# Context sums on VectorE, norms placed between the context's value products, a two-pass router projection, and one product ahead of a mask

## The edit

The four token sums of each context group move from GpSimd to VectorE, to the beginning of the group's value products. The statistics and norms of tiles 0 and 1 move from the jobs into the value products of group 1 and to just behind them. ScalarE's splits of the next context group's pieces move behind its bank copies in group 0's jobs, and in group 1 one piece goes ahead of the weights' splits. The router's first projection holds high parts and low parts of c1 in different columns of one stationary block, and so takes two passes for each chunk where it took three. At the end of the feed-forward jobs, p4 goes ahead of a mask.

```diff
@@ FeedForward.__init__, high_constants, low_constants
-        self.c1_s = n.at(-8192, "c1_s", [P, 2, KC, P], F32R)
+        self.c1_s = n.at(-8192, "c1_s", [P, KC, P], F32R)
-            self.nc.scalar.activation(self.c1_s[:, 0], self.c1_raw[:], ACT.Copy).then_inc(self.c_high, 1)
+            self.nc.scalar.activation(self.c1_s[:], self.c1_raw[:], ACT.Copy).then_inc(self.c_high, 1)
-            self.nc.vector.tensor_tensor(self.c1_s[:, 1], self.c1_raw[:], self.c1_s[:, 0],
-                                         ALU.subtract).then_inc(self.c_low, 1)
+            raw, to = [part.rearrange("p c (r s k) -> p (c r) s k", s=2, k=RANK)[:, :, 1]
+                       for part in (self.c1_raw[:], self.c1_s[:])]
+            self.nc.vector.tensor_tensor(to, raw, to, ALU.subtract).then_inc(self.c_low, 1)
@@ project_t
-            last = three_passes(self.nc, self.piece_bank(T)[:], [self.c1_s[:, s, c] for s in range(2)],
-                                [x[:, s, c % 2] for s in range(2)], c == 0, c == KC - 1)
+            for s in range(2):
+                last = self.nc.tensor.matmul(self.piece_bank(T)[:], self.c1_s[:, c], x[:, s, c % 2],
+                                             start=c + s == 0, stop=c + s == KC)
@@ gpsimd
-            pr.weight_sums(pool, 0)
-            for which in range(4):
-                pr.token_sum(nc.gpsimd, 0, which)
-            pr.weight_sums(pool, 1)
+            for job in range(2):
+                pr.weight_sums(pool, job)
-                    if 7 in (*pieces_of(job)[0], *pieces_of(job)[1]):
+                    if e > 0 and 7 in (*pieces_of(job)[0], *pieces_of(job)[1]):
                         for which in range(4):
                             pr.token_sum(nc.gpsimd, e + 1, which)
@@ scalar
-                    if e == 1 and v == 3:
-                        pr.root(act, 1)
+                    if e == 1 and v in (3, 6):
+                        pr.root(act, v // 6)
...
+                    ahead = 1 if e == 1 else 0
+                    for i in pieces_of(job)[0][:ahead]:
+                        token_piece(e + 1, i)
                     pr.high_w1(act, job + 1)
                     pr.high_w2(act, job + 1)
...
-                    if job in (1, pr.FIRST_JOB[2] + 2, pr.FIRST_JOB[2] + 4):
-                        pr.root(act, {1: 0}.get(job, 2 + (job - pr.FIRST_JOB[2] - 2) // 2))
-                    for i in pieces_of(job)[0]:
-                        token_piece(e + 1, i)
+                    if job - pr.FIRST_JOB[2] in (2, 4):
+                        pr.root(act, 1 + (job - pr.FIRST_JOB[2]) // 2)
+
+                    if e > 0:
+                        for i in pieces_of(job)[0][ahead:]:
+                            token_piece(e + 1, i)
...
                     pr.copy_u2(act, job)
-                    for i in pieces_of(job)[1]:
+                    for i in pieces_of(job)[1 if e > 0 else 0]:
                         token_piece(e + 1, i)
...
                     pr.copy_u3(act, job)
+                    if e == 0:
+                        for i in pieces_of(job)[1]:
+                            token_piece(e + 1, i)
@@ vector
-                    if e == 1:
-                        if v == 1:
-                            for r in range(TC):
-                                pr.statistics(dve, 1, r)
-                        if v == 2:
-                            pr.variance(dve, 1)
-                        if v == 3:
-                            pr.invert(dve, 1)
-                            for r in range(TC):
-                                pr.normalize(dve, 1, r)
                     if v == 0 and e > 0:
                         pr.add_c12(dve, pr.FIRST_JOB[e] - 1)
+                    if v == 0 and e < 2:
+                        for which in range(4):
+                            pr.token_sum(nc.vector, e, which)
+                    if e == 1:
+                        if v == 3:
+                            pr.invert(dve, 0)
+                            for r in range(TC):
+                                pr.normalize(dve, 0, r)
+                        if v in (1, 3):
+                            for r in range(TC):
+                                pr.statistics(dve, v // 2, r)
+                            pr.variance(dve, v // 2)
...
                 pr.low_sums(dve, e, 3)
+                if e == 1:
+                    pr.invert(dve, 1)
+                    for r in range(TC):
+                        pr.normalize(dve, 1, r)
...
-                    if job == 0 or at_job in (1, 3):
-                        tile = 0 if job == 0 else 2 + at_job // 2
+                    if at_job in (1, 3):
+                        tile = 2 + at_job // 2
...
-                    if job == 1 or at_job in (2, 4):
-                        tile = 0 if job == 1 else 1 + at_job // 2
+                    if at_job in (2, 4):
+                        tile = 1 + at_job // 2
@@ tensor, end of the feed-forward jobs
                 ff.score(pe, *scores_of_job(last)[2])
+                ff.p4(pe, last)
                 ff.mask(pe, 2 * NI * p + 2)
-                ff.p4(pe, last)
                 ff.p3(pe, last)
@@ kernel (host layout of c1 and c2: eight blocks of RANK columns where there were four, each followed by unused ones)
-    for r in range(P // RANK_STEP):
-        at = slice(r * RANK_STEP, r * RANK_STEP + RANK)
+    for r in range(P // RANK):
+        at = slice(r * RANK, (r + 1) * RANK)
```

## What the kernel has to compute

```python
x = x + xattn(layernorm(x), ctx)     # x and ctx: 32 x 64 x 512, fp32
x = x + ffn(layernorm(x))

def xattn(latents, context):         # 32 query heads, 4 key/value heads of 128
    hidden = concatenate([context, latents], axis=1)
    q, k, v = latents @ Wq, hidden @ Wk, hidden @ Wv
    return softmax(q @ k.T / sqrt(128)) @ v @ Wo

def ffn(xf):                         # INTER 1792, blocks of 32, RANK 16
    inter = xf @ c1_w.T @ c2_w.T     # the router: one winner in each block of 32
    idx = argmax(inter.reshape(-1, 56, 32), -1) + arange(0, 1792, 32)
    return relu(einsum('bkm,bm->bk', w1[idx], xf)) @ w2t[idx]
```

## Where the time went without the edit

| what | value |
|---|---|
| time, median of 3 runs | 1473.69 us (1464.35 to 1473.73) |
| the profiled execution | 1473.24 us, span 1471.4 us |
| TensorE (PE) busy | 1447.2 us, 98% of the span, 7300 matmuls |
| VectorE / ScalarE / GpSimd busy | 922.5 / 814.5 / 494.1 us |
| TensorE in the chain that ended last | 94% |
| TensorE waiting for the copied winners (`ff_chosenT`) before a mask, L1365 | 2.0 us, 2 times |
| TensorE waiting for low parts of context sums (`pr_odd`, L289) | 1.0 us, once |
| VectorE sum of 1024 fp32 a partition, L289, median | 1227 ns |
| GpSimd sum of 1024 fp32 a partition, L236, median | 2401 ns |

### Profiler output for the unedited kernel

The page is one execution under the profiler, slowest core; times in us unless marked ns, Lnnn a source line. Parts: engine busy times, 40 slices in busy tenths (PEclk is TensorE's granted clock), DMA queues, the critical chain, the costliest instruction groups (busy, mean ns, idle before and its releaser), DMA issues.

```text
span 1471.4 us, 22409 instructions
## 1 busy us (share of the span) xinstructions
PE 1447.2 (98%) x7300; PEld 1197.3 (81%) x7300; DVE 922.5 (63%) x1651; ACT 814.5 (55%) x2073; POOL 494.1 (34%) x454
## 2 busy tenths in 40 slices
PE   7799999999999999999999999999999999999999
PEld 6678888888888888888888888888887877778776
DVE  6743634425646566667666666677668778777763
ACT  5364455434446566666666666666665344743442
POOL 5753343604333133333333333333334222121310
PEclk9899999999999999999999999999999999999999
DMA  7335444435653455445444445455422466335542
GB/s 258 120 109 198 175 147 169 160 127 189 229 200 129 172 186 150 161 141 172 139 165 131 157 140 172 151 186 158 129 87 100 151 213 197 128 108 184 182 149 94
DMA packets 105969, 232.29 MB, mean 158 GB/s; under 512 B 9600, under 2 KB 25984, under 8 KB 105344
## 3 DMA queue, kind: packets, MB, share of 16 engines
q1 hardware_dynamic: 104704, 225.61, 46.2%
q10 hardware_dynamic: 1152, 5.24, 0.9%
HBM read 157.42 MB, written 73.40 MB: 157 GB/s over the span
## 4 chain that ended last, share of the span: by engine, by line
PE 94%; DVE 2%; POOL 1%; DMA 1%; ACT 1%; issue 1%; SPq 0%; ACTq 0%; DVEq 0%; POOLq 0%
PE bank L74 27%; PE bank L76 26%; PE bank L75 26%; PE bank L884 8%; PE bank L896 4%; PE bank L1345 1%; PE bank L1365 1%; PE bank L1356 1%; POOL pr_xf L236 1%; DMA pr_wraw<-w_pairs 1%; PE bank L1324 0%; PE bank L620 0%; DVE pr_x_in L326 0%; SPq L506 0%; DVE ff_x L326 0%
## 5 line engine op out<-in xcount | busy, mean ns | idle before, releaser
L759 POOL TENSOR_TENSOR at_wo_s<-at_wo_raw,at_wo_s 128x512 fp32r<-128x512 f32 x128 | 165.4, 1293 | 426.7 <-ACT at_wo_s L804 426.7
L787 ACT ACTIVATE at_e<-bank,at_negmax 128x128 f32<-128x128 f32 x512 | 181.5, 367 | 168.4 <-DVE at_negmax L838 168.3
L74 PE MATMUL bank<-at_wo_s,at_o 128*128 128x512 f32 x512 | 221.7, 433 | 0.2 <-DVE at_o L830 0.2
L76 PE MATMUL bank<-at_wo_s,at_o 128*128 128x512 f32 x512 | 201.9, 394 | 0.0
L75 PE MATMUL bank<-at_wo_s,at_o 128*128 128x512 f32 x512 | 200.4, 391 | 0.0
L347 DVE SCALAR_TENSOR_TENSOR pr_qo<-bank,pr_qo 128x512 f32<-128x512 f32 x120 | 82.5, 687 | 176.6 <-PE bank L76 95.5
L268 ACT ACTIVATE pr_qo<-bank 128x512 f32<-128x512 f32 x160 | 95.6, 598 | 173.2 <-PE bank L76 171.7
L74 PE MATMUL bank<-pr_odd,pr_wop 128*128 128x512 f32 x400 | 158.8, 397 | 3.7 <-ACT pr_qo L268 2.6
L76 PE MATMUL bank<-pr_odd,pr_wop 128*128 128x512 f32 x400 | 156.2, 391 | 0.0
L75 PE MATMUL bank<-pr_odd,pr_wop 128*128 128x512 f32 x400 | 155.9, 390 | 0.0
L830 DVE TENSOR_TENSOR at_o<-bank,at_o 128x512 fp32r<-128x512 f32 x128 | 88.5, 691 | 87.8 <-ACT at_o L778 87.8
(11 more groups left out here) (153 smaller groups left out, 3388.2 us busy)
## 6 DMA issues: line engine op xcount, KB each, us to landing
q_d<-pr_qo SPq DMA_DIRECT2D x64, 512.0 KB, 2.6
at_q<-q_d SPq DMA_DIRECT2D x64, 512.0 KB, 3.5
at_wo_raw<-wo SPq DMA_DIRECT2D x128, 256.0 KB, 2.7
pr_wraw<-w_pairs SPq DMA_DIRECT2D x40, 512.0 KB, 3.5
h_d<-ff_ho SPq DMA_DIRECT2D x28, 512.0 KB, 2.6
ff_hid<-h_d SPq DMA_DIRECT2D x56, 256.0 KB, 3.0
v_d<-pr_vo SPq DMA_DIRECT2D x32, 256.0 KB, 2.0
k_d<-pr_qo SPq DMA_DIRECT2D x16, 512.0 KB, 2.9
```

The source lines that it names most:

```text
L74: nc.tensor.matmul(out, sh, mh, start=start, stop=False, skip_group_check=read_between)
L76: return nc.tensor.matmul(out, sl, mh, start=False, stop=stop, skip_group_check=read_between)
L759: self.nc.gpsimd.tensor_tensor(to[:, 1], self.wo_raw[:, number % 2], to[:, 0], ALU.subtract).then_inc(self.wo_low, 1)
L787: last = self.nc.scalar.activation(self.e[:, i], self.s_ps[:, i * KEYS:(i + 1) * KEYS], ACT.Exp, bias=self.negmax[:, i:i + 1], accum_out=s ...
```

## A guess before measuring

TensorE, busy for 98% of the span, was taken to bound the kernel. Savings of 5.5 + 2.6 + 1.2 + 1.7 + 2.8 + 3.5 + 1.0 = 18.3 us gave 1455.4 us; predicted 1455.5 us, range 1449.5 to 1463.5 us.

## Measured

New time over old: 0.9923, so faster.

| | before | after |
|---|---|---|
| median (range), 7 runs each | 1465.32 us (1463.47 to 1473.85) | 1457.29 us (1456.26 to 1457.65) |
| profiled execution, span | 1471.4 us | 1455.1 us |

The ratio of the means is 0.9923, with a 95% interval of 0.9895 to 0.9951: faster, by 0.8%. Against the lower four of the seven runs of before alone (median 1464.66 us) the gain is 7.4 us, 0.5%. The times of before lie in two groups, four runs from 1463.47 to 1465.32 us and three from 1473.69 to 1473.85 us; the trace that was read ahead of the prediction is one of the longer group. Over all 51 timed runs of before in this study 15 were of the longer group. The times after form one group, and each of these runs has a mean granted clock of 1.000; the longer runs of before have 0.996 or 0.997 where it was recorded.

What follows compares the result with a forecast made beforehand.

Steps and rivals of the forecast that it cites:

- 5.5 us for a bank addition behind four norms: TensorE's largest wait, for a VectorE addition behind four normalizations of 7.87 us; moving the norms among value products should remove 5.5 us.
- 1.7 and 2.8 us for lower clock: Time lost in windows with clock 0.83 and 0.66 after the two longer waits; it should come back without the waits.
- 2.6 us for a ScalarE copy: TensorE's wait for a copy behind weight splits that waited for GpSimd; with the weight sum some 10 us earlier, 2.6 us go.
- 1.2 us for a transposed piece: TensorE's wait for a transposed piece; it should go, 1.2 us, with the piece put ahead.
- 4.5 us for the router and the mask: Feed-forward part: 3.5 us from router matmuls dropped, 1.0 us from p4 ahead of the mask.
- 3.5 us for 16 passes fewer: The router drops 16 of its 48 matmuls, at 0.22 us each 3.5 us, all on TensorE.
- The product ahead of the mask: p4 ahead of the mask: half of a 2.0 us wait goes, 1.0 us; p4 still waits for its ScalarE copy.
- The rival of a loss: Context sums meet GpSimd's weight sums, 2.8 us each; eight, 22.5 us, become TensorE waits: about 1478 us, called unlikely.

## Afterwards

### Why the prediction was right, and where its sum went wrong

The kernel was forecast at 1455.5 us and took 1457.29 us. It became faster by 0.8%, less than the 1.2% that the forecast meant, because the time of before was not what one trace said. Of the outcomes, a gain of over 1% had been given 0.68; what came, within 1%, had 0.30.

**The main cause of the outcome.** TensorE was busy for 98% of the span, and the change takes idle time and passes from it. Against a trace of before at 1463.97 us, the gain of 6.9 us (spans 1462.0 and 1455.1 us) has two parts. In the context groups 4.0 us: the first score product of the attention moved from 440.2 to 436.2 us, and TensorE's waits from 28 to 95 us fell from 4.8 to 1.5 us (its bank additions no longer stand behind statistics and norms on VectorE, its copies no longer behind pieces that wait for DMA), which accounts for 3.3 of it; the other 0.7 us are no more than the same code differs by between two traces (440.2 and 440.9 us). In the feed-forward network 2.9 us: with that part alone, the stretch from that product to the end fell from 1021.8 to 1018.9 us, and the time by 3.2 us. On top, no execution of some 9 us more was seen after the change, where 15 of 51 runs of the kernel before were of that kind. The seven runs after would show none by chance once in 11 times; together with ten runs in which the norms alone were moved, once in some 370.

**The step that failed: the waits of one execution were taken for those of the kernel.** The sum put 5.5 us for a bank addition behind four norms, and 1.7 and 2.8 us for lower clock, on the account of every run. A second trace of the unchanged kernel, at 1463.97 us, has 1.4 us in place of the 5.5 and a granted clock of 1.00 in both windows that had shown 0.83 and 0.66 of full speed. Its first score product came 9.4 us earlier, exactly the difference of the spans. The time of 1464.35 us among the three known runs was the sign that was not used.

The forecast time did not hang on this, only the gain did. Against the longer trace 16.3 of the 18.3 us came: the 5.5 us whole, 1.9 of the 2.6 us for a ScalarE copy, 0.4 of the 1.2 us for a transposed piece, 2.9 of the 4.5 us for the router and the mask, 1.0 us for low parts that the sum had left out, and 4.6 us that are left for the clock, put at 4.5 us. The same waits read in the shorter trace, with nothing for the clock, are 1.4 + 1.9 + 1.2 us, which with 4.5 us for the router and the mask make 9.0 us and, taken from 1463.97 us, 1455.0 us. So the time was forecast by a sum whose terms were mostly right for the trace that it was read from. Luck has a small part: the 1.0 us left out made up for some of what the copy, the piece and the router did not give.

**How the longer execution comes about, as far as two traces show it.** VectorE's norms slow down beside GpSimd: four took 1.92 us with GpSimd idle, 5.14 us beside the end of a weight sum and low parts of about 1.4 us each, and 7.87 us where the last two met token sums of about 2.5 us and took 2.56 us each. In the longer trace an earlier wait was 2.65 instead of 1.86 us and the clock of TensorE fell after it (0.83 in that window: from 41 to 44 us the matmuls start 0.43 us apart instead of 0.23 us, its lower level of 1.2 GHz). VectorE's norms began 4 us later, 1.6 us of it in two operations of four elements ahead of them that met GpSimd's low parts; GpSimd's low parts began only 0.9 us later, its token sums 0.4 us later, and so the norms slid onto the token sums. Then TensorE idled 5.5 us and the window after it had 0.66. What tips an execution into this is not shown. The wait of 2.65 us alone hardly does it: in the trace with the token sums moved alone a wait of 2.54 us at the same product was followed by a clock of 1.00. An earlier difference is that the first four token sums on GpSimd took 12.33 us in the longer trace and 11.37 or 11.38 us in the four others that have them there. Moving the norms alone left ten runs from 1462.24 to 1464.49 us, but so did moving the sums alone or ScalarE's order alone leave ten runs without a long one; the feed-forward part alone kept two in ten. With a share of 15 in 51, ten without one come up by chance about once in 30 times, so any one of these may be luck, hardly all. Nor did the lower clock go with any one part: four of ten runs with the norms moved, six with the sums, one with ScalarE's order and seven with sums and order together have a mean clock of 0.998 or 0.999. The full change has 1.000 in all seven.

The Trainium skill, "SBUF — State Buffer", section "Who interferes with whom", states that VectorE and GpSimd share a pair of ports, held for a whole instruction while the other blocks, and that a VectorE instruction with at most one SBUF input outside its two-port modes is not concerned. The trace is in line with it: a norm lasts about as long as the GpSimd operation beside it (2.56 us beside token sums of 2.5 us), while four statistics, which read one tile, took 2.46 us both beside a busy GpSimd (in the shorter trace of before, at 38 us) and beside an idle one (after, at 59 us). That the norms run in a two-port mode no row shows.

**The 2.6 us wait for a ScalarE copy: right that it would go, wrong why.** The reason given was that the weight sum comes 10 us earlier. With the token sums moved alone, the weight split did end early, at 34 us, and TensorE still waited 2.5 us: the copy stood behind two pieces that ScalarE splits, which waited for their DMA until 36.3 us. With ScalarE's order changed alone, so that the copy stands ahead of those pieces, the wait was 0.5 us, behind 1.2 us for low parts; with both changed it was gone, and so was the wait for low parts ahead of it. The 1.2 us wait for a transposed piece was forecast to go; it fell to 0.5 us, with one more of 0.3 us in front of it.

**Waits in a row do not add.** The parts of the context change, one at a time, moved the first score product from 440.2 us to 439.5 (norms), 440.1 (sums), 440.3 (ScalarE's order) and 439.2 us (sums and order): 0.7, 0.1, -0.1 and 1.0 us, one trace each. With the feed-forward part alone, which leaves this code as it was, it came at 440.9 us, so that moves of 0.7 us say little. All of them together moved it by 4.0 us. TensorE freed of one wait came to the next sooner and waited there: with sums and order changed, 0.91 us at an addition behind the statistics, where the unchanged code had none. The norms with the sums, and the norms with the order, were not run, so whether all three are needed for the 4.0 us is open.

**The router and the mask.** The forecast of 3.5 us for 16 passes fewer was the right rate, but 1.2 us of it came back: ahead of the first product of the feed-forward jobs TensorE now waits 1.4 instead of 0.2 us for an addition to `at_x`, the last of the attention, on VectorE. Eight passes fewer ahead of it bring TensorE there 1.8 us sooner, counted from the first score product, and VectorE's addition came only 0.6 us sooner. With the feed-forward part alone this wait was 1.42 us too. The product ahead of the mask gave 0.8 us (2.0 us of waits became 1.2 us, now for p4's ScalarE copy), against 1.0 us forecast; 0.2 us of it came back ahead of the mask itself.

**The rival of a loss** did not come: it held that context sums on VectorE might take 2.8 us each beside GpSimd and stall TensorE, and they took 6.25 and 5.42 us for four, since GpSimd had only weight sums beside the first set and almost nothing beside the second. Value products covered both sets.

### What to carry to other kernels

When the times of a kernel lie in two groups, find out which of them the trace belongs to before its waits go into a sum; a second trace is cheap beside a wrong account. When a late copy stands behind several things in an engine's program order, taking away the one that it waits for shows the next one, so look at what else stands ahead. In a chain of short waits on the engine that bounds the kernel, the parts of a change can be worth 1 us or less singly and 4 us together, so test them together before dropping one, and take two traces of the same code to see how far single waits vary (0.3 to 1.5 us for one of them here).

### What the runs showed of the hardware that was not expected

A VectorE operation of four elements a partition, 0.16 us long by itself, lasted 1.22 us beside GpSimd's low parts in the longer trace of before and 2.19 us in the middle of its token sums in the shorter one:

```profile
51.28 1.22 DVE L84 SCALAR_TENSOR_TENSOR pr_step<-pr_var,pr_step 128x4 f32<-128x4 f32 x1
63.68 2.19 DVE L82 TENSOR_TENSOR pr_step<-pr_guess 128x4 f32<-128x4 f32 x1
```

In these rows meeting GpSimd cost up to one operation of GpSimd (1.3 and 2.5 us there), however small VectorE's was; the same kind of operation took 0.16 to 0.67 us beside a busy GpSimd in the shorter trace, at 48 to 50 us. It goes the other way too: a weight sum on GpSimd took 0.74 us alone and 1.60 to 1.85 us beside VectorE's token sums.
